# A Perceiver block on one NeuronCore: its last stage turned so that features lie on partitions

## The chip, the cores and the metric

The kernel runs on one core of one Trainium2 chip. Its time is the device time of one execution in microseconds (us). Three executions are at hand, and their median is what counts. Matrix products run on TensorE (PE; the loading of its stationary operand is called PEld), elementwise work on VectorE (DVE), ScalarE (ACT) and GpSimd (POOL), and SyncE (SP) issues most transfers.

## What is computed

The input `x` is 64 tokens of 128 features, and the context is 6272 rows of 128 features. All is float32.

```
xl = ln(x)
Kn = Vn = ln(ctx)*g1 + b1 ; Qn = ln(xl)*g1 + b1
q, k, v = Qn@wq, Kn@wk, Vn@wv            (16 heads of 64)
o = (q/|q|) @ (k/|k|).T @ v              (no softmax)
y = xl + o@wo + bo
y = y + gelu(ln(y)*g2 + b2 @ w1 + b1) @ w2 + b2
x1 = x + y
x2 = x1 + attn(ln(x1))                   (16 heads of 8, causal, decay gamma^i, no softmax)
out = x2 + 0.5*(silu(ln(ln(x2))*g @ fc1 + c1) @ fc2 + c2)
```

Here ln subtracts the mean over the 128 features and divides by sqrt(variance + 1e-5); fc1 and fc2 are int32 tables with a scale per column. Because there is no softmax, the sum over the context of k/|k| times v can be taken as one 128x1024 matrix G per core, and only the end of the kernel sees the 64 tokens.

## The kernel before, in words

The program is written out by hand: each engine has its own instruction list, semaphores order them, and nothing is scheduled automatically. An engine takes its list strictly in order.

**The loop over the context.** The context is cut into 49 tiles of 128 rows (`TILES`), in groups of four. For tile s, PE makes the keys (`keys`, six products of 512 columns from a high and a low part, L956 to L958) in one of two PSUM buffers `k_ps`. ACT squares them (L536), DVE sums the squares of each head (`head_sums`, L702), ACT takes the root (L545), DVE inverts it (L710) and multiplies the keys by it into `kn` (`normalise`, L718). ACT rounds `kn` to `kn_hi` (L521), POOL subtracts to get `kn_lo` (L415), and PE adds tile s-2 (`add_high`, L982, L986, L987) and the low part of s-3 (`add_low`, L995) to G in two PSUM banks. Keys of tile s wait until tile s-2 has been normalised. The last tile is added whole (`add_exact`, L969). From tile 40 on DVE has no context statistics left to make, so its list is, per tile, two sums, then twice an inverse and a normalise.

**The tail.** When G is done, ACT and DVE copy its halves (`gT`, L632 and L845), and PE multiplies each head by the folded value weights (L1079) and by the queries (L1090), which gives `oT`, the attention result with features on partitions. From there on the rows of PSUM are tokens: PE adds `oT` times `wo` to a residual (L1098), with tokens as the stationary columns, into `ps[0:64, bank, 0:128]`. Each of the three layer norms (`layernorm`, L834 to L841) is `bn_stats`, `bn_aggr`, a root on ACT of one number per token, an inverse, and a subtract-and-multiply to `t_hat`; PE turns `t_hat` (`hat_transpose`, L1103), and DVE brings it back with gain and shift as `hatT` (L859, L867, L897). `hidden` (L1114) makes the 512 hidden features in four products of 64 columns over a bias that `hidden_bias` (L1109) has put in PSUM; ACT applies Gelu or Silu in two halves (L643, L662); four products (L1132, L1177) come back to tokens. `residual` (L1072) puts what is to be added into PSUM ahead of them. Between the two MLPs lies the small attention (L1139 to L1163). `keep_clock` (L1001) multiplies zeros so that PE is not idle while others work. ACT loads a new function table (1.28 us) for Gelu, for the root again, and for Silu (`load_table`).

**POOL's tail.** After its last `kn_lo` POOL makes the decay table of the small attention and the scaled int weights `fc1_d` and `fc2_d` (`weight_extra`).

The two lines of the old tail to hold on to are these:

```
last = mm(ps[0:TOK, 6, 0:D], oT[:, c, :], wo_s[:, c, :], start=False, stop=(c == PAIRS - 1))
nc.tensor.transpose(ps[:, bank, 0:TOK], t_hat[:, n, :], ident[0:TOK, 0:TOK]).then_inc(hatT_ps, 1)
```

Of the kernel before, what the change touches and what calls it, by code (L numbers as in the profile page):

```python
# [23 lines left out]
ALU = mybir.AluOpType  # L24
ACT = mybir.ActivationFunctionType
AX_X = mybir.AxisListType.X
# [10 lines left out]
LATE = TILES - 8  # L37
X_AT, Q_AT, QT_AT, V_AT = 1, 8, 12, 16
# [32 lines left out]
def build_kernel(nc, x, ctx_rows, wq, wk, wv, wo, w1, w2, wqT, wkT, wvT, woT, fc1, fc2, cols_consts, rows,  # L71
                 chunk_select, bias_rows, out):
    ctx = ExitStack()
    with ctx:
# [58 lines left out]
        x_b2 = sb("x_b2", [TOK, D])  # L133
        xq = sb("xq", [TOK, D])
# [19 lines left out]
        eps_tile = sb("eps_tile", [P, 3])  # L154
# [5 lines left out]
        x1_r = sb("x1_r", [TOK, D])  # L160
        t_bn = sb("t_bn", [TOK, 3, 9])
        t_mv = sb("t_mv", [TOK, 3, 2])
        t_std = sb("t_std", [TOK, 3, 2])
        t_r = sb("t_r", [TOK, 3, 2])
        t_hat = sb("t_hat", [TOK, 3, D])
        hatT = sb("hatT", [P, 3, P])
        h1 = sb("h1", [P, MC * TOK])
        x2_r = sb("x2_r", [TOK, D])
# [5 lines left out]
        u = sb("u", [TOK, D])  # L174
        x3_u = sb("x3_u", [TOK, D])
        fb_half = sb("fb_half", [TOK, D])
        x3_r = sb("x3_r", [TOK, D])
# [8 lines left out]
        misc = ps[:, 7, :]  # L186

# [76 lines left out]
        tbn_ready = sem("tbn_ready")  # L264
        tmv_ready = sem("tmv_ready")
# [3 lines left out]
        hatT_ps = sem("hatT_ps")  # L269
        hatT_ready = sem("hatT_ready")  # L270
# [3 lines left out]
        rest_ready = sem("rest_ready")  # L274
# [7 lines left out]
        t_eps = sem("t_eps")  # L282
# [83 lines left out]
        def _(pool):  # L366
# [6 lines left out]
            nc.gpsimd.memset(t_bn[:, :, 6:8], 0.0).then_inc(t_eps, 1)  # L373
            nc.gpsimd.memset(t_bn[:, 0:2, 8:9], D * EPS).then_inc(t_eps, 1)
            nc.gpsimd.memset(t_bn[:, 2:3, 8:9], D * EPS * EPS / (1.0 + EPS)).then_inc(t_eps, 1)
# [42 lines left out]
            def weight_extra(j):  # L418
# [6 lines left out]
                elif j == 1:  # L425
                    nc.gpsimd.tensor_scalar(fc2_f[:, :, :], fc2_q[:, :, :], -128.0, 1.0, ALU.add,
# [43 lines left out]
            for s in range(2, TILES):  # L470
# [13 lines left out]
                if s >= LATE:  # L484
                    residual_extra(s - LATE)
            for j in (4, 5, 6, 7, 0, 1, 2, 3):
                weight_extra(j)
# [3 lines left out]
        def _(act):  # L491
# [143 lines left out]
            for half in range(2):  # L635
                act.wait_ge(oT_ps, half + 1)
                nc.scalar.activation(oT[0:XD, 4 * half:4 * half + 4, :], ps[0:XD, 4 - 2 * half, 0:256],
                                     ACT.Copy).then_inc(oT_ready, 1)
            deviation(0)
            load_table(ACT.Gelu, 1)  # L640
            for half in range(2):
                act.wait_ge(h1_ps, half + 1)
                nc.scalar.activation(h1[:, 2 * TOK * half:2 * TOK * (half + 1)], ps[:, 7 - 4 * half, 0:2 * TOK],  # L643
                                     ACT.Gelu).then_inc(h1_ready, 1)
# [5 lines left out]
            for half in range(2):  # L650
# [3 lines left out]
                                     ps[at:at + 64, 1, 256 + at:320 + at].rearrange("p (j c e) -> p j c e", j=2, e=AD),  # L654
                                     ACT.Copy).then_inc(v_ready, 1)
            deviation(2)
            nc.scalar.activation(t_std[:, 2, 1:2], t_mv[:, 2, 1:2], ACT.Sqrt, bias=eps_c(2, TOK),
                                 scale=1.0).then_inc(t_std_ready, 1)
            load_table(ACT.Silu, 3)
            for half in range(2):  # L660
                act.wait_ge(h2_ps, half + 1)
                nc.scalar.activation(h2[:, 2 * TOK * half:2 * TOK * (half + 1)], ps[:, 7 - 4 * half, 0:2 * TOK],  # L662
                                     ACT.Silu).then_inc(h2_ready, 1)
# [3 lines left out]
        def _(dve):  # L667
# [57 lines left out]
            nc.vector.memset(eps_tile[:, 2:3], EPS - EPS * EPS / (1.0 + EPS)).then_inc(eps_ready, 1)  # L725
# [66 lines left out]

            def group_stats(group, places):
# [22 lines left out]
            for s in range(1, TILES):  # L816
# [13 lines left out]
                query_part(s)  # L830

            def layernorm(n, summed):

                nc.vector.bn_stats(t_bn[:, n, 0:6], summed).then_inc(tbn_ready, 1)  # L834
                dve.wait_ge(tbn_ready, n + 1)
                dve.wait_ge(t_eps, 3)
                nc.vector.bn_aggr(t_mv[:, n, :], t_bn[:, n, :]).then_inc(tmv_ready, 1)
# [3 lines left out]
                nc.vector.tensor_scalar(t_hat[:, n, :], summed, t_mv[:, n, 0:1], t_r[:, n, 0:1],  # L841
                                        ALU.subtract, ALU.mult).then_inc(hat_ready, 1)
# [6 lines left out]
            for half in range(2):  # L849
# [4 lines left out]
            dve.wait_ge(y1_ready, 1)  # L854
            layernorm(0, ps[0:TOK, 6, 0:D])
            dve.wait_ge(res_ready, 3)
            nc.vector.tensor_tensor(x1_r[:, :], ps[0:TOK, 6, 0:D], x_b2[:, :], ALU.add).then_inc(rest_ready, 1)
            dve.wait_ge(hatT_ps, 1)
            nc.vector.tensor_scalar(hatT[:, 0, 0:TOK], ps[:, 5, 0:TOK], col[:, 2:3], col[:, 3:4],  # L859
                                    ALU.mult, ALU.add).then_inc(hatT_ready, 1)  # L860

            dve.wait_ge(y2_ready, 1)
            layernorm(1, ps[0:TOK, 0, 0:D])
            nc.vector.tensor_tensor(x2_r[:, :], ps[0:TOK, 0, 0:D], row[0:TOK, R_ABO:R_ABO + D], ALU.add).then_inc(rest_ready, 1)

            dve.wait_ge(hatT_ps, 2)
            nc.vector.tensor_copy(hatT[:, 1, :].rearrange("p (a t) -> p a t", a=2),  # L867
                                  ps[:, 6, 0:TOK].unsqueeze(1).broadcast_to([P, 2, TOK])).then_inc(hatT_ready, 1)
# [7 lines left out]
                k_groups[:, :, :], ps[:, 5, 0:TOK].unsqueeze(1).broadcast_to([P, ROWG, TOK]), col[:, 7:8],  # L876
# [9 lines left out]
            nc.vector.tensor_copy(a_outT[:, :], ps[:, 6, 0:TOK]).then_inc(aoT_ready, 1)  # L886

            dve.wait_ge(y3_ready, 1)
            layernorm(2, ps[0:TOK, 1, 0:D])
            dve.wait_ge(t_std_ready, 4)  # L890
            nc.vector.reciprocal(t_r[:, 2, 1:2], t_std[:, 2, 1:2]).then_inc(tr_ready, 1)
            dve.wait_ge(tr_ready, 4)
            nc.vector.tensor_scalar(u[:, :], ps[0:TOK, 1, 0:D], t_mv[:, 2, 0:1], t_r[:, 2, 1:2],
                                    ALU.subtract, ALU.mult).then_inc(u_ready, 1)
            dve.wait_ge(hatT_ps, 3)
            dve.wait_ge(gain_ready, 1)
            nc.vector.tensor_scalar(hatT[:, 2, 0:TOK], ps[:, 6, 0:TOK], fc_gain[:, :], col[:, 5:6],  # L897
                                    ALU.mult, ALU.add).then_inc(hatT_ready, 1)
            dve.wait_ge(u_ready, 1)
            nc.vector.tensor_tensor(x3_u[:, :], ps[0:TOK, 1, 0:D], u[:, :], ALU.add).then_inc(u_ready, 1)  # L900
            dve.wait_ge(u_ready, 2)
            nc.vector.tensor_tensor(x3_r[:, :], x3_u[:, :], fb_half[:, :], ALU.add).then_inc(rest_ready, 1)
            dve.wait_ge(y4_ready, 1)
            dve.wait_ge(rest_ready, 3)
            nc.vector.scalar_tensor_tensor(y_out[:, :], ps[0:TOK, 0, 0:D], 0.5, x3_r[:, :],
# [319 lines left out]
```

## Time and profile before

| | us |
|---|---|
| median of 3 executions | 187.2 (187.04 to 187.35) |
| the profiled execution | 187.18 |
| its span, first to last instruction | 185.1 |
| PE busy | 178.3 (96%) |
| DVE busy | 161.5 (87%) |
| ACT busy | 151.8 (82%) |
| POOL busy | 142.7 (77%) |
| last sum into G to the end of the program | about 23.5 |

The span is one execution seen by the hardware profiler. Between the profiled execution and its span lie 2.1 us that belong to no instruction. A busy share is of the span; matmul records overlap, so PE at 96% is not PE at its peak. The context loop takes about seven eighths of the span, the tail one eighth.

### The profile page before, as it was taken

The page shows a single profiled execution, that of the slowest core. Times are in us where ns is not written, and L with a number is a line of the kernel's source. Part 1 is how long each engine was busy: PE and PEld are TensorE (multiplying, and loading weights), DVE is VectorE, ACT ScalarE, POOL GpSimd, SP SyncE. Part 2 cuts the span into 40 slices and gives each one's busy share as a digit, 9 for nine tenths or more (in the row PEclk, how much of TensorE's full clock was granted, in tenths as well). Part 3 has the DMA queues.
Part 4 walks back from the last instruction along what each step waited for, and adds up shares of the span by engine and source line. Part 5 has one row for each costly group of instructions (what it writes and reads, how often), then busy time and mean ns, then how long its engine had stood idle before and what let it go on. Part 6 is the DMA issues. An engine that isn't in the chain of part 4 may idle for free.

```text
span 185.1 us, 3032 instructions
## 1 busy us (share of the span) xinstructions
PE 178.3 (96%) x871; PEld 131.2 (71%) x871; DVE 161.5 (87%) x457; ACT 151.8 (82%) x394; POOL 142.7 (77%) x137
## 2 busy tenths in 40 slices
PE   7899999999999999999999999999999999999894
PEld 2365665678887788878888888888788787586543
DVE  2899999999999899999999999999999999533560
ACT  3456799998999999999999999999898898226241
POOL 1327179989979989999999999999979989791000
PEclk9999999999999999999999999999999999999999
DMA  5899302001002020010010200000000000000000
GB/s 175 287 312 372 109 2 60 0 0 57 0 4 58 2 57 1 0 60 0 12 45 0 60 4 0 0 0 0 0 4 2 2 0 0 0 4 0 0 4 7
DMA packets 5904, 7.85 MB, mean 42 GB/s; under 512 B 496, under 2 KB 3576, under 8 KB 5888
## 3 DMA queue, kind: packets, MB, share of 16 engines
q1 hardware_dynamic: 5520, 7.11, 12.3%
q10 hardware_dynamic: 368, 0.56, 0.9%
q8 instruction: 7, 0.11, 0.3%
q14 instruction: 9, 0.07, 0.1%
HBM read 7.63 MB, written 0.03 MB: 41 GB/s over the span
## 4 chain that ended last, share of the span: by engine, by line
PE 68%; DVE 14%; ACT 8%; POOL 5%; DMA 2%; issue 2%; SPq 0%; POOLq 0%; ACTq 0%; DVEq 0%
PE ps L956 9%; PE ps L995 9%; PE ps L957 9%; PE ps L958 9%; PE ps L987 9%; PE ps L986 8%; PE ps L927 3%; DVE kn L718 3%; DVE n L702 3%; ACT kn_hi L521 3%; POOL kn_lo L415 3%; ACT k_sq L536 2%; DMA ctx_s<-in_ctx 2%; PE ps L982 2%; POOL z_lo L398 1%
## 5 line engine op out<-in xcount | busy, mean ns | idle before, releaser
L415 POOL TENSOR_TENSOR kn_lo<-kn,kn_hi 128x1024 fp32r<-128x1024 f32 (+1 forms) x45 | 103.5, 2310 | 6.2 <-ACT kn_hi L521 6.0
L718 DVE SCALAR_TENSOR_TENSOR kn<-rinv,ps 128x512 f32<-128x512 f32 x98 | 66.3, 677 | 1.7
L702 DVE TENSOR_REDUCE n<-k_sq 128x8 f32<-128x512 f32 x98 | 62.7, 679 | 1.7 <-ACT k_sq L536 1.3
L536 ACT ACTIVATE k_sq<-ps 128x512 f32<-128x512 f32 x98 | 53.8, 597 | 2.2 <-PE ps L958 0.8
L521 ACT ACTIVATE kn_hi<-kn 128x512 fp32r<-128x512 f32 x86 | 54.1, 637 | 1.3 <-DVE kn L718 0.2
L956 PE MATMUL ps<-wk_lo,zT_hi 128*128 128x512 f32 x96 | 40.3, 420 | 0.2 <-DVE zT_lo L695 0.2
L958 PE MATMUL ps<-wk_hi,zT_hi 128*128 128x512 f32 x96 | 37.9, 395 | 0.0
L957 PE MATMUL ps<-wk_hi,zT_lo 128*128 128x512 f32 x96 | 37.9, 395 | 0.0
L986 PE MATMUL ps<-kn_hi,z_lo 128*128 128x512 f32 x86 | 35.7, 416 | 0.1
L987 PE MATMUL ps<-kn_hi,z_hi 128*128 128x512 f32 x86 | 33.9, 394 | 0.0
L995 PE MATMUL ps<-kn_lo,z_hi 128*128 128x512 f32 x86 | 27.2, 395 | 0.0
L545 ACT ACTIVATE nrm<-n 128x8 f32<-128x8 f32 x98 | 20.8, 213 | 4.6 <-DVE n L702 4.6
L956 PEld LDWEIGHTS ps<-wk_lo,zT_hi 128*128 128x128 f32 x96 | 18.0, 188 | 6.9 <-issue 2.3
L958 PEld LDWEIGHTS ps<-wk_hi,zT_hi 128*128 128x128 f32 x96 | 18.0, 187 | 4.4
L957 PEld LDWEIGHTS ps<-wk_hi,zT_lo 128*128 128x128 f32 x96 | 18.1, 188 | 3.8 <-issue 0.4
L986 PEld LDWEIGHTS ps<-kn_hi,z_lo 128*128 128x128 f32 x86 | 16.1, 188 | 6.0 <-issue 1.3
L987 PEld LDWEIGHTS ps<-kn_hi,z_hi 128*128 128x128 f32 x86 | 16.2, 188 | 4.3 <-issue 1.0
L995 PEld LDWEIGHTS ps<-kn_lo,z_hi 128*128 128x128 f32 x86 | 16.1, 188 | 3.8
L710 DVE RECIPROCAL rinv<-nrm 128x8 f32<-128x8 f32 x98 | 18.8, 192 | 0.0
L529 ACT ACTIVATE z<-ctx_s,ln_c,ln_r 128x128 f32<-128x128 f32 x42 | 18.5, 496 | 0.0
L398 POOL TENSOR_TENSOR z_lo<-z,z_hi 128x512 fp32r<-128x512 f32 (+1 forms) x12 | 15.0, 1247 | 1.0
L670 DVE BATCH_NORM_STATS2 bn<-ctx_s 128x6 f32<-128x128 f32 x49 | 11.7, 250 | 0.3 <-DMA ctx_s<-in_ctx 0.3
(162 smaller groups left out, 172.4 us busy)
## 6 DMA issues: line engine op xcount, KB each, us to landing
ctx_s<-in_ctx SPq DMA_DIRECT2D x11, 256.0 KB, 2.7
row<-in_rows SPq DMA_DIRECT2D x1, 832.0 KB, 6.2
wk_s<-in_wk ACTq DMA_DIRECT2D x2, 256.0 KB, 3.8
wv_s<-in_wv SPq DMA_DIRECT2D x1, 512.0 KB, 5.4
wq_s<-in_wq SPq DMA_DIRECT2D x1, 512.0 KB, 4.0
wo_s<-in_wo SPq DMA_DIRECT2D x1, 512.0 KB
w_s<-in_w SPq DMA_DIRECT2D x2, 256.0 KB, 4.0
fc_q<-in_fc SPq DMA_DIRECT2D x2, 256.0 KB, 4.4
```

Source lines behind the costliest of these rows:

```text
L415: nc.gpsimd.tensor_tensor(kn_lo[:, buf, at:INNER], kn[:, buf, at:INNER], kn_hi[:, buf, at:INNER].bitcast(F32), ALU.subtract).then_inc(kn_l ...
L521: nc.scalar.activation(kn_hi[:, buf, c], kn[:, buf, c], ACT.Copy).then_inc(kn_hi_ready[half], 1)
L536: nc.scalar.activation(k_sq[:, buf, half * HALF:(half + 1) * HALF], k_ps[buf][:, half, :], ACT.Square).then_inc(sq_ready, 1)
L545: nc.scalar.activation(nrm[:, buf, half * HH:(half + 1) * HH], n2[:, buf, half * HH:(half + 1) * HH], ACT.Sqrt).then_inc(nrm_ready, 1)
L702: nc.vector.tensor_reduce(n2[:, buf, half * HH:(half + 1) * HH], heads(k_sq[:, sq, :])[:, half * HH:(half + 1) * HH, :], AX_X, ALU.add).th ...
L718: nc.vector.scalar_tensor_tensor(heads(kn[:, buf, :])[:, h, :], rinv[:, buf, h].unsqueeze(2).broadcast_to([P, HH, XD]), 1.0 / TINY, k_ps[k ...
L956: mm(o, hi, wk_lo[:, c], start=True, stop=False)
L957: mm(o, lo, wk_hi[:, c], start=False, stop=False)
L958: mm(o, hi, wk_hi[:, c], start=False, stop=True).then_inc(k_ready, 1)
L986: mm(o, z_lo[:, slot, place, :], kn_hi[:, buf, c], start=False, stop=False)
L987: mm(o, z_hi[:, slot, place, :], kn_hi[:, buf, c], start=False, stop=False)
L995: last = mm(o, z_hi[:, slot, place, :], kn_lo[:, buf, c], start=False, stop=False)
```

## The change

From `oT` on, everything keeps features on partitions, in `xT = ps[:, 6, 0:64]`.

- **Mean by centred weights.** The mean over the features is taken out ahead of time: `wo`, `w2` and the small attention's output weights have their mean over the output columns subtracted (`wo_c`, `w2_c`, `woa_c`), and so have the three additive rows (`centred`). DVE makes the row sums of the weights inside the context loop, after tiles 42, 43, 44 and 45 (`weight_means`), and centres the rows after the loop, ahead of its copy of G. POOL subtracts the means after its last `kn_lo`, ahead of the decay table.
- **Variance by PE.** ACT (DVE for the second norm) squares `xT`, PE multiplies by a matrix of 1/128 (`variance`), ACT takes the root of 128x64 numbers, DVE inverts them (128x128 in the third norm, which needs two different roots) and multiplies `xT` by them into `hatT`. `bn_stats`, `bn_aggr`, `t_hat` and the transposes are gone. The shift of the norm is multiplied through the weights and added by `hidden_bias`, which now has four products more.
- **Raw sums.** The last residual needs the sum that is not centred, so a second accumulator `rawT` receives the same products with the plain weights (`raw_y1`, and one product after each later stage).
- **Two column blocks.** Products that give 64 tokens are made as two products of 64 stationary columns, into partitions 0 to 63 and 64 to 127 (`product`).
- `keep_clock` in the tail becomes `hold_clock`, of 256 columns.

```diff
+W_AT = TILES - 7
...
-                    nc.gpsimd.tensor_scalar(fc2_f[:, :, :], fc2_q[:, :, :], -128.0, 1.0, ALU.add,
+                    nc.gpsimd.tensor_scalar(fc2_f[:, :, :], fc2_q[:, :, :], -128.0, 0.5, ALU.add,
...
+            pool.wait_ge(w_mean_ready, 1)
+            centre_wo(0)
+            centre_wo(1)
...
+            nc.gpsimd.tensor_tensor(w2_c[:, :, :], w2_s[:, :, :],
...
+            def squares(n, count):
+                act.wait_ge(y1_ready if n == 0 else y3_ready, count)
+                nc.scalar.activation(ln_sq[:, n, :], xT, ACT.Square).then_inc(ln_sq_ready, 1)
+
             def deviation(n):
-                act.wait_ge(tmv_ready, n + 1)
-                nc.scalar.activation(t_std[:, n, 0:1], t_mv[:, n, 1:2], ACT.Sqrt).then_inc(t_std_ready, 1)
+                act.wait_ge(var_ps, n + 1)
+                if n < 2:
+                    nc.scalar.activation(t_std[:, n, 0:TOK], varT[:, 0:TOK], ACT.Sqrt, bias=eps_c(0),
+                                         scale=1.0).then_inc(t_std_ready, 1)
+                else:
+                    nc.scalar.activation(t_std[:, n, :], varT, ACT.Sqrt).then_inc(t_std_ready, 1)
...
+            def weight_means(s):
...
+                if s in (W_AT, W_AT + 1):
+                    half = s - W_AT
+                    c = slice(half * PAIRS // 2, (half + 1) * PAIRS // 2)
+                    nc.vector.tensor_reduce(w_sum[:, c], wo_s[:, c, :], AX_X, ALU.add).then_inc(w_sum_ready, 1)
...
+            dve.wait_ge(res_ready, 3)
+            terms = (xl_bo[:, :], x_b2[:, :], row[0:TOK, R_ABO:R_ABO + D])
+            for n, term in enumerate(terms):
+                nc.vector.bn_stats(c_bn[:, n, :], term).then_inc(c_bn_ready, 1)
...
+            def inverse_deviation(n, width=TOK):
                 dve.wait_ge(t_std_ready, n + 1)
-                nc.vector.reciprocal(t_r[:, n, 0:1], t_std[:, n, 0:1]).then_inc(tr_ready, 1)
+                nc.vector.reciprocal(t_r[:, n, 0:width], t_std[:, n, 0:width]).then_inc(tr_ready, 1)
...
+            def product(into, weights, x, start=False, stop=False):
+
+                for at in (0, TOK):
+                    last = mm(into[at:at + TOK, :], weights[:, at:at + TOK], x, start=start, stop=stop, skip_group_check=True)
+                return last
+
+            def hold_clock(products):
+                for _ in range(products):
+                    mm(ps[:, 2, 256:512], zeros[:, 0:P], zeros[:, 0:256], start=True, stop=True, skip_group_check=True)
...
+            def hidden_bias(n, weights, beta):
+
+                for half in range(2):
+                    at = (n * MC + 2 * half) * TOK
+                    mm(hid_ps[half], biasT[:, :], sel[:, at:at + 2 * TOK], start=True, stop=False, skip_group_check=True)
+                for c in range(MC):
+                    product(hid_ps[c // 2][:, (c % 2) * TOK:(c % 2 + 1) * TOK], weights[:, c * P:(c + 1) * P],
+                            col[:, beta:beta + 1].broadcast_to([P, TOK]))
...
+            hidden_bias(0, w1_s, 3)
...
+            raw_y1(0, 4)
+            pe.wait_ge(ones_ready, 3)
+            variance(0)
+            raw_y1(4, PAIRS)
+            hold_clock(3)
+            pe.wait_ge(hat_ready, 1)
             hidden(w1_s, 0, h1_ps)
...
+            hold_clock(7)
```

Three places show how the instruction lists move.

DVE's list in the context loop at the end of tile 42, before (`kn<-rinv,ps` is the normalise, `n<-k_sq` the head sums of the next tile):

```order
L710 RECIPROCAL rinv<-nrm 128x8
L718 SCALAR_TENSOR_TENSOR kn<-rinv,ps 128x512
L710 RECIPROCAL rinv<-nrm 128x8
L718 SCALAR_TENSOR_TENSOR kn<-rinv,ps 128x512
L702 TENSOR_REDUCE n<-k_sq 128x8 x2
```

and now:

```order
L763 RECIPROCAL rinv<-nrm 128x8
L771 SCALAR_TENSOR_TENSOR kn<-rinv,ps 128x512
L763 RECIPROCAL rinv<-nrm 128x8
L771 SCALAR_TENSOR_TENSOR kn<-rinv,ps 128x512
L852 TENSOR_REDUCE w_sum<-wo_s 128x4
L755 TENSOR_REDUCE n<-k_sq 128x8 x2
```

A sum over 512 elements of `wo` stands between the normalise of one tile and the head sums of the next; tiles 43 and 44 have one such row each too, and tile 45 a smaller one and a multiplication.

PE's list from the queries' product (L1090 before, L1164 now) to the first hidden layer, before:

```order
L1090 MATMUL ps<-qnT,m_s 64x64 x16
L1098 MATMUL ps<-wo_s,oT 64x128 x8
L1109 MATMUL ps<-sel,biasT 128x128 x2
L1001 MATMUL ps<-zeros 128x512 x4
L1103 MATMUL ps<-cst_col,t_hat 128x64
L1001 MATMUL ps<-zeros 128x512
L1114 MATMUL ps<-hatT,w_s 128x64 x4
```

and now (`w_s` is `w1_s`, `ones_d` the 1/128 matrix of the variance):

```order
L1164 MATMUL ps<-qnT,m_s 64x64 x16
L1172 MATMUL ps<-sel,biasT 128x128 x2
L1141 MATMUL ps<-cst_col,w_s 64x64 x8
L1141 MATMUL ps<-oT,wo_c 64x64 x16
L1136 MATMUL ps<-cst_col,x_raw 128x64
L1141 MATMUL ps<-oT,wo_s 64x64 x8
L1141 MATMUL ps<-ln_sq,ones_d 64x64 x2
L1141 MATMUL ps<-oT,wo_s 64x64 x8
L1146 MATMUL ps<-zeros 128x256 x3
L1141 MATMUL ps<-hatT,w_s 64x64 x8
```

The bias products have moved from behind the output projection to in front of it, and a turned row and four raw products (eight instructions on `wo_s`, two to a product) stand between the projection and the variance.

PE's list from the small attention's last product (L1157, now L1248) on, before:

```order
L1157 MATMUL ps<-scores,v_slots 32x64 x8
L1072 MATMUL ps<-x_r,cst_col 64x128
L1163 MATMUL ps<-attn_w,a_outT 64x128
L1109 MATMUL ps<-sel,biasT 128x128 x2
L1001 MATMUL ps<-zeros 128x512 x3
L1103 MATMUL ps<-cst_col,t_hat 128x64
L1001 MATMUL ps<-zeros 128x512
L1114 MATMUL ps<-hatT,fc_d 128x64 x4
```

and now:

```order
L1248 MATMUL ps<-scores,v_slots 32x64 x8
L1172 MATMUL ps<-sel,biasT 128x128 x2
L1141 MATMUL ps<-cst_col,fc_d 64x64 x8
L1141 MATMUL ps<-a_outT,woa_c 64x64 x2
L1141 MATMUL ps<-a_outT,attn_w 64x64 x2
L1257 MATMUL ps<-eps_row,ones_row 128x128
L1146 MATMUL ps<-zeros 128x256
L1260 MATMUL ps<-ln_sq,ones_d 128x128
L1146 MATMUL ps<-zeros 128x256 x5
L1141 MATMUL ps<-hatT,fc_d 64x64 x8
```

Again the bias stands in front of the output projection, and a raw product, an epsilon product and one product of zeros stand ahead of the variance.

## Rows read from the trace of the kernel before

**Rows 1.** Stretches (us): PE, PEld, DVE, ACT, POOL busy (instructions), clock, DMA share, GB/s.

```profile
142.00:151.00 9.00, 9.00 (x44) 7.03 (x43) 8.69 (x19) 7.58 (x20) 8.38 (x7) 1.00 0.00 1
...
171.60:178.00 6.40, 5.90 (x41) 3.22 (x41) 3.52 (x12) 0.73 (x4) 0.00 (x0) 1.00 0.01 3
```

**Rows 2.** Timeline of DVE at the loop's end: start, us, line [idle before <-releaser].

```profile
144.48 0.69 DVE L718 SCALAR_TENSOR_TENSOR kn<-rinv,ps 128x512 f32<-128x512 f32 x1
145.24 1.28 DVE L702 TENSOR_REDUCE n<-k_sq 128x8 f32<-128x512 f32 x2
...
156.91 1.27 DVE L702 TENSOR_REDUCE n<-k_sq 128x8 f32<-128x512 f32 x2
158.10 0.19 DVE L710 RECIPROCAL rinv<-nrm 128x8 f32<-128x8 f32 x1
...
159.16 0.69 DVE L718 SCALAR_TENSOR_TENSOR kn<-rinv,ps 128x512 f32<-128x512 f32 x1
161.70 0.69 DVE L845 COPY gT<-ps 128x512 f32<-128x512 f32 x1 [1.85 <-PE ps L969]
```

**Rows 3.** Timeline at the loop's end: POOL's last kn_lo, PE's last sums into G.

```profile
157.74 1.28 POOL L415 TENSOR_TENSOR kn_lo<-kn,kn_hi 128x512 fp32r<-128x512 f32 x1 [0.75 <-ACT kn_hi L521]
...
159.78 1.88 PE L969 MATMUL ps<-kn,z 128*128 128x512 f32 x4
```

**Rows 4.** Groups by line and shape: total busy us, mean ns of one | idle before.

```profile
L710 DVE RECIPROCAL rinv<-nrm 128x8 f32<-128x8 f32 x98 | 18.8, 192 | 0.0
L681 DVE RECIPROCAL ln_r<-ln_std 128x4 f32<-128x4 f32 x11 | 1.8, 168 | 0.0
L839 DVE RECIPROCAL t_r<-t_std 64x1 f32<-64x1 f32 x3 | 0.5, 155 | 0.8 <-ACT t_std L628 0.8
L867 DVE COPY hatT<-ps 128x128 f32<-128x128 f32 x1 | 0.3, 291 | 0.2 <-PE ps L1103 0.2
L886 DVE COPY a_outT<-ps 128x64 f32<-128x64 f32 x1 | 0.2, 224 | 0.4 <-PE ps L1157 0.4
...
L624 ACT ACT_TABLE_LOAD x2 | 2.6, 1283 | 0.0
L643 ACT ACTIVATE h<-ps 128x128 f32<-128x128 f32 x2 | 0.6, 278 | 0.8 <-PE ps L1114 0.8
```

**Rows 5.** The chain of waits in the tail, in order of time: start us, us, what.

```profile
162.45 0.69 PE ps L1079 x16
...
164.58 1.93 PE ps L1098 x16
166.51 0.64 PE ps L1109 x4
...
168.76 1.10 PE ps L1114 x8
...
170.22 0.32 PE ps L1001
...
171.60 0.30 DVE t_bn L834
...
173.69 0.45 PE ps L1139 x2
...
175.17 1.13 PE ps L1149 x4
...
177.95 0.30 DVE t_bn L834
...
180.14 1.10 PE ps L1114 x8
181.25 0.22 PE ps L1001
181.47 1.03 PE ps L1177 x8
182.52 0.28 DVE y_out L905
```

More of the change, by code:

```diff
@@ L133, in build_kernel @@
         x_b2 = sb("x_b2", [TOK, D])
+        x_rows = sb("x_rows", [TOK, 2, D])
+        x_raw = sb("x_raw", [TOK, D])
+        c_bn = sb("c_bn", [TOK, 3, 6])
+        c_mv = sb("c_mv", [TOK, 3, 2])
+        centred = sb("centred", [TOK, 3, D])
+        w_sum = sb("w_sum", [P, PAIRS + MC + 1])
+        w_mean = sb("w_mean", [P, PAIRS + MC + 1])
+        wo_c = sb("wo_c", [P, PAIRS, D])
+        w2_c = sb("w2_c", [P, MC, D])
+        woa_c = sb("woa_c", [P, D])
+        ones_d = sb("ones_d", [P, P])
+        eps_row = sb("eps_row", [1, 2, TOK])
         xq = sb("xq", [TOK, D])
@@ L638, in _ @@
                                      ACT.Copy).then_inc(oT_ready, 1)
+            squares(0, 1)
             deviation(0)
@@ L1068, in _, with turned @@
             add_exact(TILES - 1, final=True)
-            def residual(bank, rest):
-                mm(ps[0:TOK, bank, 0:D], ident[0:TOK, 0:TOK], rest[:, :], start=True, stop=False)
+            def turned(into, rows, start, stop):
+                mm(into, rows, ident[0:TOK, 0:TOK], start=start, stop=stop, skip_group_check=True)
+            def product(into, weights, x, start=False, stop=False):
[5 more added lines that the diff above has]
+                    mm(ps[:, 2, 256:512], zeros[:, 0:P], zeros[:, 0:256], start=True, stop=True, skip_group_check=True)
             pe.wait_ge(wv_ready, 2)
@@ L1082, in _ @@
                 last.then_inc(m_ready, 1)
-            pe.wait_ge(res_ready, 3)
-            residual(6, xl_bo)
+            pe.wait_ge(centred_ready, 1)
+            turned(xT, centred[:, 0, :], True, False)
             pe.wait_ge(qnT_ready, 1)
@@ L1092, in _, with hidden, variance @@
                 last.then_inc(oT_ps, 1)
-            pe.wait_ge(in_tail_w, 16 * 7)
+            def hidden_bias(n, weights, beta):
[5 more added lines that the diff above has]
+                            col[:, beta:beta + 1].broadcast_to([P, TOK]))
+            def hidden(weights, n, done):
+                for c in range(MC):
+                    last = product(hid_ps[c // 2][:, (c % 2) * TOK:(c % 2 + 1) * TOK], weights[:, c * P:(c + 1) * P],
+                                   hatT[:, n, 0:TOK], stop=(c % 2 == 1))
+                    if c % 2 == 1:
+                        last.then_inc(done, 1)
+            def variance(n):
+                pe.wait_ge(ln_sq_ready, n + 1)
+                product(varT[:, 0:TOK], ones_d, ln_sq[:, n, :], start=True, stop=True).then_inc(var_ps, 1)
+            pe.wait_ge(in_bias, 16)
+            pe.wait_ge(in_pool_w, 48)
+            hidden_bias(0, w1_s, 3)
             for half in range(2):
+                pe.wait_ge(wo_c_ready, half + 1)
                 pe.wait_ge(oT_ready, half + 1)
```

236 lines of the change are left out of this document (125 added, 111 removed).

## The prediction

> **What bounds the kernel now.** I read the stretches first. In the last third of the context loop PE is busy without a gap at the full clock (1.00, the 2.4 GHz level), but DVE is busy 8.69 of 9 us too [rows 1]: two engines are full, and the reader is to see that work given to DVE there has no room of its own. The timeline of DVE shows how little. Two head sums hold it for 1.19 us (156.91 to 158.10), so one sum of 512 elements is 0.60. A normalise is followed by the next sums 0.60 later when DVE is behind (0.69 with its end overlapped), and 0.76 later where it waits for squares (144.48 to 145.24) [rows 2]. There are three such gaps of 0.1 to 0.2 us from tile 43 on, 0.4 us together. After its last normalise DVE is free from 159.8 to 161.7, 1.9 us, because it waits for PE's last sums into G [rows 2].
>
> In the tail I read the chain of waits in order of time, since there every step waits for the one before. Its marks are the copy of G (161.70), the three norms' starts (166.55, being the end of the output projection; 171.60; 177.95), the first product behind each (168.76, 173.69, 180.14), the small attention's scores (175.17) and the output (182.52) [rows 2, 5]. So the norms take 2.21, 2.09 and 2.19 us, and the whole tail to the output 20.8.
>
> **The loop and the centred rows.** The change puts on DVE three sums of 512 elements, 1.8 us, and one of 128 with a dependent multiplication of 13 columns, which I take as 0.4 (0.2 for the sum, 0.2 for waiting on its result, from the nearest small row, the 0.19 inverse [rows 2]). Of these 2.2 us the 0.4 of gaps is taken up; 1.8 remain, and DVE has no later slack to give them back. Then come nine small instructions for the centred rows, of 0.15 to 0.3 us each [rows 4, 5] with ends that overlap: 1.5 us. The copy of G can then start at 159.8 + 1.8 + 1.5 = 163.1. By the other way round, `kn_lo` of tile 47 ends at 159.0 + 1.8 = 160.8 (it follows the late normalise through ACT), and PE then needs its low product (0.23) and the last sums (1.9) [rows 3]: 163.0. Both say **+1.4**. The bounds: +1.0, if the small multiplication and the subtractions overlap more, and +1.9, if the gaps are not taken up. POOL's new work, three subtractions of 512 columns near 1.28 [rows 3] and some 1.8 us of smaller ones, pushes the decay table and the int weights back by 5.7 us; they end near 174.5 and are first waited for near 176 and 179, so I cost them at nothing. If that cover went, decay would hold the small attention.
>
> **How PE's pieces are priced.** (a) A product in two column blocks: L1079 has that shape today, 16 records in 0.69 with 0.22 for the last to land, 0.029 a record; a product is four records, 0.12. The old forms cost 0.11 to 0.12 a record at two records a product (L1098, L1114, L1132 by L1177) [rows 5]. (b) A change of shape: one product of 512 zeros costs 0.32 behind another shape and 0.22 behind its own, and the two bias products cost 0.64 for four records [rows 5], so a change is 0.10 for one record and 0.15 to 0.2 for a pair. A single product of another shape is then 0.3 to 0.36. (c) A product of 256 zeros is 0.11, half of 0.22.
>
> **The inverse.** It was of one number per token, 155 ns. Now it is of 64, 64 and 128 columns. The rows give 168 ns for 4 columns and 192 for 8: 6 to 6.5 ns a column [rows 4], against 1 ns a column for a copy (291 for 128 columns, 224 for 64) [rows 4]. I take 6.5: 0.56, 0.56 and 0.97 us. The low bound is the copy's slope, 0.22, 0.22 and 0.28. The Trainium skill, "VectorE: DVE Perf Modes", section "First, the fixed hardware budget", says that a reciprocal is an iterated divide with a repeat count of 8; taken as eight cycles of that page's 0.96 GHz it would be 8.3 ns a column, an estimate, and the sum would end 0.5 us higher. The trace has no wide inverse to say.
>
> **The tail, stage by stage, against 20.8 us.**
> - Copy of G to first norm: PE's row that opens `xT` has a new shape (+0.15). The bias (0.64) and its four products (0.66 with the change) now stand ahead of the projection; 0.4 of that falls into PE's wait for `oT`. The projection falls from 1.93 to 32 records, 1.15. Sum +0.3.
> - Norm 1: ACT's square is near 0.25 (278 ns for 128 columns [rows 4]) and would be ready 0.32 after the projection, but the variance product stands behind the raw row and four raw products, so it lands at 1.12. Then the root 0.35 (near 278 ns [rows 4], an added bias and the hand-overs), the inverse 0.59, the multiply 0.34, 0.06 to PE: 2.46 against 2.21, +0.25.
> - Hidden layer to second norm: hidden 0.46 to its last record, a turned row 0.36, seven products of zeros 0.86, `w2_c` 0.66, landing 0.27: 2.6 against 2.84, -0.2. Gelu's second half is ready by about 1.0, so PE's queue is the limit, and behind it the table (1.28 [rows 4]) ends just in time.
> - Norm 2: two DVE instructions (0.5), the variance behind four raw products and one of zeros, root, inverse 0.59, multiply: 2.24 against 2.09, +0.15.
> - Queries to scores: a row more on PE, +0.1.
> - Scores to third norm: the second bias group, 0.64 + 0.66, stands between the attention's last product and the output projection, where the copy of its result needs only 0.3 or so, less the old residual's pair: +0.6.
> - Norm 3: the raw product, the epsilon pair and one of zeros delay the variance to 1.02; root of 128 columns 0.32, inverse 1.0, multiply 0.34: 2.73 against 2.19, +0.55.
> - Hidden layer to output: hidden is shorter, but a row, four products of zeros and two changes stand ahead: +0.15.
>
> The tail's sum is 0.3 + 0.25 - 0.2 + 0.15 + 0.1 + 0.6 + 0.55 + 0.15 = **+1.9**. With +1.4 the profiled execution's 187.18 us becomes 190.5; that execution stands 0.02 below the median of 187.2, so the forecast is 190.4.
>
> **The rivals.**
> 1. *The fillers are free*: what PE is given besides the chain (bias products, raw sums, zeros) lies in waits and delays nothing. Then the stages lose 1.1 in the first, 0.5 in norm 1, 1.0 behind it, 0.1 in norm 2, 0.2 before the scores, 0.7 before norm 3, 0.3 in it and 0.6 at the end: 4.5 less, 185.9, faster than before. It decides from about 3.3 of these 4.5. For it: PE is busy 5.90 of 6.40 us in the second part of the tail already [rows 1], part of it with zeros, of which the chain shows only 0.22 or 0.32 at a time [rows 5]. Against it: PE takes its list in order, and the bias stands ahead of the projection, not behind it. 10%.
> 2. *The wide inverse costs a copy's slope*: -0.34, -0.34, -0.69, so 189.0. Against it stand the 98 and 11 inverses of rows 4. 15%.
> 3. *DVE's debt is paid in full and the inverse is dearer still*: the gaps are not taken up (+0.5) and each column costs more than 6.5 ns (up to +0.4): 191.3. 15%.
> 4. *TensorE's clock falls in the tail*, since norms 1 and 3 now leave PE without work for about 1 us and more behind their zeros. It was 1.00 there [rows 1]; at the 1.2 GHz level some 3 us of PE's records on the path would double: 193.5. 5%.
> 5. *The loop takes the sums for nothing*, since keys and `kn_hi` have 1 to 2 us of lead: +0.4 instead of +1.4, 189.4. Against it: DVE itself is the full engine. 5%.
>
> **How the numbers follow.** The forecast as worked out has 50%, 190.4. Cases 2 and 5 pull down to 189, case 3 up to 191.3; the pricing of some fifteen changes of shape can be off by half a microsecond either way. The range 188.3 to 191.8 leaves out case 1 and case 4 and a little on each side. A measurement tells 0.2% (0.4 us) from no change. Faster has case 1 nearly whole, 0.09; same the part of it that hides only three quarters, 0.05; slower the rest, 0.86.
>
> **What would show it.** In the changed profile DVE's normalise of tile 48 should end near 161.6 and the copy of G start near 163.1, with DVE's own subtractions right ahead of it or PE's sums as releaser. The inverse of 64 columns should read about 0.56 and the one of 128 about 0.97. Sixteen records of hidden should span 0.7. The first variance should start behind a turned row and four raw products on PE, with ACT's square long done; the third norm should start about 2.6 us later than 177.95, and the output come near 185.8. The forecast is wrong if the projection starts as soon as `oT` is there, if the variance products start 0.3 after each norm's start, or if the copy of G comes before 162.7.

## The result and the profile after

The changed kernel takes 191.37 us (median of 4 executions, 191.18 to 191.56) against 187.27 (187.04 to 187.4) for the kernel before on the same chip: ratio 1.0217, 95% interval 1.0204 to 1.0229. The forecast was 190.4, the range 188.3 to 191.8. The profiled execution took 191.56, span 189.4; its clock is 1.00 throughout.

The timeline of DVE in the changed kernel, one sum of tile 44 and then from the tile of the last sum to the copy of G (columns as in [rows 2]):

```profile
149.40 0.68 DVE L854 TENSOR_REDUCE w_sum<-w_s 128x4 f32<-128x512 f32 x1
...
152.24 0.69 DVE L771 SCALAR_TENSOR_TENSOR kn<-rinv,ps 128x512 f32<-128x512 f32 x1
152.85 0.28 DVE L856 TENSOR_REDUCE w_sum<-attn_w 128x1 f32<-128x128 f32 x1
153.16 0.87 DVE L859 TENSOR_SCALAR w_mean<-w_sum 128x13 f32<-128x13 f32 x1
153.94 1.26 DVE L755 TENSOR_REDUCE n<-k_sq 128x8 f32<-128x512 f32 x2
...
161.89 0.69 DVE L771 SCALAR_TENSOR_TENSOR kn<-rinv,ps 128x512 f32<-128x512 f32 x1
162.50 0.28 DVE L905 BATCH_NORM_STATS2 c_bn<-xl_bo 64x6 f32<-64x128 f32 x1
...
163.30 0.53 DVE L911 TENSOR_SCALAR centred<-xl_bo,c_mv 64x128 f32<-64x128 f32 x1
163.75 0.49 DVE L911 TENSOR_SCALAR centred<-x_b,c_mv 64x128 f32<-64x128 f32 x1
164.16 0.49 DVE L911 TENSOR_SCALAR centred<-row,c_mv 64x128 f32<-64x128 f32 x1
164.58 0.67 DVE L920 COPY gT<-ps 128x512 f32<-128x512 f32 x1
```

And POOL's timeline in the same stretch:

```profile
148.13 2.43 POOL L439 TENSOR_TENSOR kn_lo<-kn,kn_hi 128x1024 fp32r<-128x1024 f32 x1 [0.70 <-ACT kn_hi L566]
151.58 2.42 POOL L439 TENSOR_TENSOR kn_lo<-kn,kn_hi 128x1024 fp32r<-128x1024 f32 x1 [1.02 <-ACT kn_hi L566]
...
161.71 2.04 POOL L513 TENSOR_TENSOR wo_c<-wo_s,w_mean 128x512 f32<-128x512 f32 x2
163.71 0.45 POOL L521 TENSOR_TENSOR x_rows<-xl_bo,x_b 64x128 f32<-64x128 f32 x1
164.12 0.45 POOL L522 TENSOR_TENSOR x_rows<-fb_half,row 64x128 f32<-64x128 f32 x1
```

Read the two together. A multiplication of 13 columns takes DVE 0.87 us; it ends at 154.03, and POOL's `kn_lo` at 154.00. The first subtraction ends at 163.83 and POOL's `wo_c` at 163.75, the next at 164.24 and 164.65, each 0.08 after one of POOL's ends (164.16, 164.57). DVE shows no gap here, and yet much of this time is waiting, as run 1 will show: of the 0.87 only 0.17 is the multiplication. The sums (TENSOR_REDUCE) show no such stretch: the one at 149.40, beside the `kn_lo` of 148.13, takes 0.68, and so does a head sum at 150.59, at a time when POOL does nothing.

PE's last sums into G, in the same stage:

```profile
162.14 1.88 PE L1032 MATMUL ps<-kn,z 128*128 128x512 f32 x4
```

They end at 164.02. So the copy waits for DVE's own list, which ends at 164.65, some 0.6 us after PE. PE's end is late too, since `kn_lo` follows DVE's late normalises.

The inverses, by line and shape, to set beside [rows 4]:

```profile
L916 DVE RECIPROCAL t_r<-t_std 128x64 f32<-128x64 f32 x2 | 1.1, 554 | 4.0 <-ACT t_std L678 4.0
L916 DVE RECIPROCAL t_r<-t_std 128x128 f32<-128x128 f32 x1 | 1.0, 953 | 2.4 <-ACT t_std L681 2.4
```

The chain of waits in the tail, to set beside [rows 5]:

```profile
165.31 0.69 PE ps L1153 x16
165.99 0.36 PE ps L1136 x2
166.35 1.08 PE ps L1164 x32
167.43 0.64 PE ps L1172 x4
168.07 1.55 PE ps L1141 x48
169.62 0.36 PE ps L1136 x2
169.98 0.76 PE ps L1141 x20
...
172.03 0.69 PE ps L1141 x16
172.72 0.36 PE ps L1136 x2
173.08 0.87 PE ps L1146 x7
173.95 1.08 PE ps L1141 x32
...
180.38 0.64 PE ps L1172 x4
181.02 0.85 PE ps L1141 x24
...
183.07 0.96 DVE t_r L916
...
184.40 0.69 PE ps L1141 x16
...
185.30 0.55 PE ps L1146 x4
185.84 1.03 PE ps L1272 x8
186.90 0.28 DVE y_out L969
```

PE stands in the chain nearly from end to end, with work that no step of the chain needs at that moment: bias products (L1172), rows turned (L1136), raw products (part of L1141), zeros (L1146). Where the old tail waited for DVE and ACT, the new one waits for PE's list.

| term | predicted | measured |
|---|---|---|
| copy of G later (161.70 to 164.58) | +1.4 | +2.9 |
| copy of G to ACT's square at 169.66 | +0.3 | +0.23 |
| norm 1 | +0.25 | +0.16 |
| hidden layer to norm 2 | -0.2 | -0.26 |
| norm 2 | +0.15 | +0.14 |
| queries to scores | +0.1 | +0.10 |
| scores to norm 3 | +0.6 | +0.60 |
| norm 3 | +0.55 | +0.41 |
| hidden layer to output | +0.15 | +0.12 |

The span grows by 4.3 (185.1 to 189.4): 2.9 ahead of the copy of G and 1.5 behind it, by rounding. Of the 2.9, some 0.27 is there by tile 42 already (its second normalise starts at 141.90 against 141.63), ahead of any work of the change; 0.2 of it is there with the landing of `cst_col` (4.16 against 3.97). It is of the single execution: the profiles of the runs below have the same normalise anywhere from 141.49 to 142.06, the latest in run 4, which is nearly the kernel before. Where places in two profiles are compared below, the difference without this offset is given too.

### The profile page after: what moved, and what is told of

It is laid out like the page before. It is cut to its first block, busy times and chain, and to the rows that moved or that the text cites. A ratio compares the mean times of both kernels' runs of the same rounds, so it can differ in the third digit from the quotient of the medians.

```text
span 189.4 us, 3347 instructions
## 1 busy us (share of the span) xinstructions
PE 179.6 (95%) x1024; PEld 133.5 (70%) x1024; DVE 164.4 (87%) x459; ACT 152.1 (80%) x395; POOL 147.9 (78%) x144
## 4 chain that ended last, share of the span: by engine, by line
DVE 52%; ACT 23%; PE 13%; issue 5%; POOL 3%; DMA 2%; SPq 0%; ACTq 0%; POOLq 0%
DVE kn L771 19%; DVE n L755 17%; ACT kn_hi L566 8%; ACT k_sq L581 7%; DVE rinv L763 5%; PE ps L1141 3%; DVE bn L723 3%; ACT nrm L590 2%; DMA ctx_s<-in_ctx 2%; ACT z L574 2%; ACT zT_hi L560 2%; DVE mv L728 1%; POOL kn_lo L439 1%; DVE t_r L916 1%; ACT zT_lo L561 1%
```

## The experiments

Theory P: PE takes its list in order, so each piece ahead of a step costs its own length. Theory A: on DVE at the loop's end the sums cost their length, and the small instructions wait for POOL as well. Each run is compared with the kernel before on its own chip; the changed kernel, at ratio 1.0217, would be 191.5 there (191.3 to 191.4 for runs 9 to 12).

**1. The small multiplication behind the loop.**

```
-                    dve.wait_ge(w_sum_ready, 4)
-                    nc.vector.tensor_scalar(w_mean[:, :], w_sum[:, :], 1.0 / D, None, ALU.mult).then_inc(w_mean_ready, 1)
...
+            dve.wait_ge(w_sum_ready, 4)
+            nc.vector.tensor_scalar(w_mean[:, :], w_sum[:, :], 1.0 / D, None, ALU.mult).then_inc(w_mean_ready, 1)
             dve.wait_ge(res_ready, 3)
```

> The 13-column multiplication w_mean of the changed kernel moves from DVE's list in tile 45 to behind the loop. It took 0.87 us there and ended with POOL's kn_lo. Theory A (DVE waits for POOL to let go of SBUF): behind the loop POOL is waiting for w_mean and runs nothing, so the multiplication takes under 0.25 us, the last normalise ends 0.8 us sooner, and the time falls by 0.4 to 0.8 us, to about 190.8. Rival B (the multiplication itself costs 0.8 us): it takes 0.8 us there too, and the time stays at 191.4. Under both the three subtractions stay at 0.4 to 0.5 us each if POOL runs beside them.

Measured: 191.38, ratio 1.0203 (1.0186 to 1.022, one execution at a lower clock left out), so about 0.2 less, which the intervals don't tell from nothing, and less than the 0.4 to 0.8 expected. Its DVE timeline:

```profile
160.79 0.69 DVE L771 SCALAR_TENSOR_TENSOR kn<-rinv,ps 128x512 f32<-128x512 f32 x1
161.40 0.17 DVE L900 TENSOR_SCALAR w_mean<-w_sum 128x13 f32<-128x13 f32 x1
...
162.28 0.48 DVE L911 TENSOR_SCALAR centred<-xl_bo,c_mv 64x128 f32<-64x128 f32 x1
162.69 1.07 DVE L911 TENSOR_SCALAR centred<-x_b,c_mv 64x128 f32<-64x128 f32 x1
163.69 0.48 DVE L911 TENSOR_SCALAR centred<-row,c_mv 64x128 f32<-64x128 f32 x1
164.10 0.67 DVE L920 COPY gT<-ps 128x512 f32<-128x512 f32 x1
```

```profile
161.64 2.04 POOL L513 TENSOR_TENSOR wo_c<-wo_s,w_mean 128x512 f32<-128x512 f32 x2 [1.00 <-DVE w_mean L900]
```

With POOL idle the same instruction takes 0.17 instead of 0.87, and the last normalise starts 1.10 earlier (0.89 without the offset at tile 42). But POOL's two subtractions, 1.02 each from 161.64, now lie over DVE's: they end near 162.66 and at 163.68, and the first two of DVE at 162.76 and 163.76. The wait moved to the next instruction of its kind, and the copy of G starts only 0.48 earlier (0.27 without the offset). One of the four executions, the profiled one, took 194.24. The stretches of its PE show why:

```profile
179.00:180.00 1.00, 0.80 (x18) 1.00 0.00 0
180.00:181.00 1.00, 1.00 (x14) 0.76 0.00 0
181.00:182.00 1.00, 1.00 (x21) 0.50 0.06 16
```

(columns: stretch, length, PE busy with its records, granted clock, DMA). From 180.5 on the clock is at its 1.2 GHz level, and the execution is 2.9 us longer than the others (191.05 to 191.46).

**2. Inverses of one column** (the other columns' inverses are left out, and the first column's value is used for all).

```
-                nc.vector.reciprocal(t_r[:, n, 0:width], t_std[:, n, 0:width]).then_inc(tr_ready, 1)
+                nc.vector.reciprocal(t_r[:, n, 0:1], t_std[:, n, 0:1]).then_inc(tr_ready, 1)
```

> The changed kernel with each of the three inverses made of one column only (0.15 us) and that column used for all tokens; all but one token's inverse is left out. Theory A (the wide inverse is on the path of every norm at 6.3 ns a column): 0.40 + 0.40 + 0.80 us less, 189.8. Rival B (PE's queue or ScalarE's table load ends each norm, so the inverse is partly covered): 0.8 us less or under, 190.6 or more.

Measured: 189.85, ratio 1.0127 (1.0112 to 1.0142): 1.7 less. The wide inverse lies on the path with its whole length, three times (0.40, 0.40 and 0.80 were expected).

**3. Both bias groups behind the variance products.**

```
-            pe.wait_ge(in_pool_w, 48)
-            hidden_bias(0, w1_s, 3)
...
             variance(0)
+            pe.wait_ge(in_pool_w, 48)
+            hidden_bias(0, w1_s, 3)
             raw_y1(4, PAIRS)
-            hold_clock(3)
```

(and the same for the second group, in place of `hold_clock(5)`; so eight products of zeros go as well, which stood behind the variance products, in waits of PE).

> The changed kernel with both groups of bias products moved from ahead of the output projection to behind the variance product of the same norm (first group in place of three products of zeros, second in place of five). Theory A (they delay the projection): the projection starts 1.0 us sooner in the first case and 0.7 in the second, some 0.3 us of the first is given back because the queue ahead of the hidden layer is then longer; 1.4 us less, 190.0. Rival B (the projection waits for the copies of oT and of the attention's result anyway): 0.3 us less or under.

Measured: 190.19, ratio 1.0168 (1.0132 to 1.0205): 1.3 less. The projection starts at 167.50, as `oT` is there, instead of behind the bias, and the attention's result meets a free PE. Three of the four executions took 190.17 to 190.20; the fourth, at a mean clock of 0.991, took 191.45.

**4. The kernel before with one part of the change:** its hidden products in two column blocks.

```
-                    last = mm(ps[:, 7 - 4 * (c // 2), (c % 2) * TOK:(c % 2 + 1) * TOK], weights[:, c * P:(c + 1) * P], hatT[:, n, 0:TOK],
-                              start=False, stop=(c % 2 == 1), skip_group_check=True)
+                    for at in (0, TOK):
+                        last = mm(ps[at:at + TOK, 7 - 4 * (c // 2), (c % 2) * TOK:(c % 2 + 1) * TOK],
+                                  weights[:, c * P + at:c * P + at + TOK], hatT[:, n, 0:TOK],
+                                  start=False, stop=(c % 2 == 1), skip_group_check=True)
```

> The kernel before with one part of the change alone: the four products of each hidden layer made in two column blocks of 64. Theory A (a record costs 0.029 us so, against 0.11): each hidden layer ends 0.4 us sooner, less 0.1 for a change of shape ahead of it, and Gelu and Silu follow; 0.5 to 0.7 us less than before, 186.6. Rival B (ScalarE's table or the zeros behind the layer end the wait): 187.2, no change.

Measured: 186.74, ratio 0.9963 (0.9948 to 0.9978): 0.7 less than before. Its last hidden layer, on PE:

```profile
180.17 0.69 PE L1115 MATMUL ps<-hatT,fc_d 128*64 128x64 f32 x16 [0.17 <-DVE hatT L897]
180.79 0.39 PE L1001 MATMUL ps<-zeros 128*128 128x512 bf16 x1
181.11 1.09 PE L1179 MATMUL ps<-fc_d,h 128*64 128x128 f32 x8
```

Sixteen records in 0.69 stand for eight in 1.10 [rows 5]; behind the other shape the zeros then cost 0.32 instead of 0.22. This part of the change is worth 0.7 us by itself.

**5. The raw products behind the variance products.**

```
-            raw_y1(0, 4)
             pe.wait_ge(ones_ready, 3)
             variance(0)
-            raw_y1(4, PAIRS)
+            raw_y1(0, PAIRS)
```

(and likewise in norms 2 and 3; of the zeros ahead of the variance there is one more in norm 2 and one fewer in norm 3, and four fewer stand behind it in norm 2).

> The changed kernel with the raw products (into rawT) put behind each variance product instead of ahead of it; the same products, all kept, with a few products of zeros fewer so that PE's sum of work stays. Theory P (PE takes its list in order, so whatever stands ahead of a variance product delays the norm): norm 1 loses 0.5 us, norm 2 0.1, norm 3 0.3, so about 0.9 us less than the changed kernel's 191.4: 190.5, ratio to the kernel before 1.017. Rival F (the filler lies in waits that exist anyway): no difference, 191.4, ratio 1.022.

Measured: 190.83, ratio 1.0181 (1.0162 to 1.0199): 0.7 less, where 0.9 was expected.

**6. Without eleven products of zeros.**

```
             turned(xT, centred[:, 1, :], False, False)
-            hold_clock(7)
...
             mm(y_ps, x3_uT[:, :], ident, start=True, stop=False, skip_group_check=True)
-            hold_clock(4)
```

> The changed kernel without the seven products of zeros ahead of the second norm's output product and without the four ahead of the last one (all else kept). Theory P: 0.75 us and 0.35 us go, less what Gelu's and Silu's second halves hold back, so 190.4 to 190.8, ratio 1.017 to 1.019. Rival C (the zeros buy the full clock: without them PE falls to the 1.2 GHz level in the tail, where the granted clock was 1.00): the records behind each place double, 2 us or more longer, 193 and above, with a granted clock near 0.5 in the profile of the tail.

Measured: 190.08, ratio 1.0142 (1.0125 to 1.0158): 1.5 less, more than expected, since the whole 0.87 and 0.55 of the two rows in the chain go and neither Gelu nor Silu holds PE up. The clock stayed at 0.999 to 1.0.

**7. The multiplication and the subtractions on ACT.**

```
+            nc.scalar.activation(w_mean[:, :], w_sum[:, :], ACT.Copy, scale=1.0 / D).then_inc(w_mean_ready, 1)
...
+            nc.scalar.activation(c_neg[:, :], c_mv[:, :, 0], ACT.Copy, scale=-1.0).then_inc(c_neg_ready, 1)
...
+                nc.scalar.activation(centred[:, n, :], term, ACT.Identity, bias=c_neg[:, n:n + 1],
+                                     scale=1.0).then_inc(centred_ready, 1)
```

> The changed kernel with the multiplication that makes w_mean and the three subtractions of the centred rows given to ScalarE, which is idle there, behind a negation of the three means; DVE keeps the sums and the statistics. Theory A (these four instructions of DVE wait for POOL, 0.7 us and 1.0 us of them is waiting, and in the run where the first alone was moved the next one paid): the copy of G starts at 163.3 instead of 164.6, 1.3 us less, 190.1, ratio 1.015. Rival L (the loop's three sums set the start of the tail through PE's last sums, and the rest only fills the wait): the copy of G starts at 164.1 or later as before, and the time stays within 0.5 of 191.4.

Measured: 190.73, ratio 1.0178 (1.0163 to 1.0194): 0.8 less, between the two. From DVE's timeline and then from ACT's:

```profile
162.87 0.69 DVE L924 COPY gT<-ps 128x512 f32<-128x512 f32 x1 [0.67 <-PE ps L1036]
```

```profile
162.78 0.38 ACT L691 ACTIVATE centred<-x_b,c_neg 64x128 f32<-64x128 f32 x1
163.07 0.39 ACT L691 ACTIVATE centred<-row,c_neg 64x128 f32<-64x128 f32 x1
163.36 0.57 ACT L695 ACTIVATE gT<-ps 128x512 f32<-128x512 f32 x1
```

DVE copies its half 1.71 us earlier (1.43 without the offset at tile 42) and now waits for PE, so its own list is worth at least that. But the first half of G is ACT's to copy, and I had put the subtractions ahead of that: it comes at 163.36. That the four instructions delayed DVE's copy is confirmed; my place for them on ACT was wrong.

**8. As 7, with the sums left out** (`w_sum` is set to zero once; the output weights aren't centred).

> As the last one, and with DVE's four sums over the output weights left out of the loop (w_sum is set to zero once at the start, so the output weights are not centred and the result is not the reference's). Theory A (DVE is full in the last third of the loop, so each sum of 0.60 us lies on the path): 1.6 to 1.8 us less than with them, 188.4, ratio to before 1.006, the last normalise starting near 159.2. Rival 5 of the prediction (the loop takes the sums for nothing): as the last one, 190.1.

Measured: 189.25, ratio 1.0099 (1.0084 to 1.0114): 1.5 less than run 7. Three sums of 0.60 and one of 0.2, less the gaps of 0.4, would be 1.6: they are paid nearly in full, and rival 5 is out.

**9. All moves together:** runs 3, 5 and 6, and run 7 with the subtractions behind ACT's copy; all of the computation kept. The raw products of norm 1 go still further back, behind the variance product of norm 2, and of the 28 products of zeros in the tail only two are left.

> The changed kernel with all the moves that the runs so far paid for, nothing of its work left out: the small multiplication and the subtractions on ScalarE, but behind its copy of G's first half this time (in the run with them ahead of it that copy started at 163.36, with DVE idle for 0.67 us before its own at 162.87); both bias groups, the raw sums and the raw residual row put where PE waits for a norm; the eleven products of zeros ahead of the two output products gone. Theory P and A (every piece ahead of a step of the chain costs its own time): 2.0 (centring) + 1.3 (bias groups) + 0.5 (raw in norm 1) + 1.4 (zeros) + 0.3 (norms 2 and 3) = 5.5 us less than 191.5: 186.0, ratio 0.993. Rival W (the waits they are moved into are too short, or the next engine takes over: Gelu's table, POOL's weights, the clock): half of it comes back, 188.5 and above, ratio over 1.005.

Measured: 187.46 (186.32 to 187.88, 12 executions), ratio 0.9998 (0.9979 to 1.0017). The twelve fall into two groups by their mean granted clock: five at 0.998 to 1.0 took 186.32 to 187.00, seven at 0.991 or below 187.38 to 187.88. The profiled one is of the latter (0.986). Its PE:

```profile
176.00:177.00 1.00, 0.54 (x19) 1.00 0.00 0
...
179.00:180.00 1.00, 0.84 (x24) 1.00 0.00 0
180.00:181.00 1.00, 1.00 (x20) 0.58 0.00 0
181.00:182.00 1.00, 1.00 (x6) 0.50 0.00 0
```

The five at the full clock have a median of 186.7, so there the moves are worth 4.6 us (5.5 expected), and the clock takes back 1.1 in more than half of the executions. From the start of the third norm's multiply to the output's copy this profile needs 3.32 us (179.42 to 182.74), the next run's, at 1.00, 2.36 (179.07 to 181.43). Up to the fall the two profiles hardly differ: in each stretch of 1 us from 172 to 180 PE is busy to the same share within 0.02.

**10. Half of the sums behind the copy of G** (otherwise as 9).

```
-                elif s == W_AT + 2:
-                    nc.vector.tensor_reduce(w_sum[:, PAIRS:PAIRS + MC], w2_s[:, :, :], AX_X, ALU.add).then_inc(w_sum_ready, 1)
...
             nc.vector.tensor_copy(gT[:, HALF:INNER], ps[:, 1, :]).then_inc(gT_hi_ready, 1)
+            nc.vector.tensor_reduce(w_sum[:, PAIRS:PAIRS + MC], w2_s[:, :, :], AX_X, ALU.add).then_inc(w_sum_ready, 1)
```

> As the last one, and with the sums over w2 and over the attention's output weight moved from DVE's loop to its idle time behind the copy of G (DVE idles for 1.7 us there); the two sums over wo stay in the loop. Theory A (a sum in the loop costs its whole length, 0.60 us and 0.2, since DVE is full): 0.6 to 0.8 us less, 185.3, ratio 0.989. Rival: the loop's end is set by POOL and PE's last sums once half of the sums is gone, and the later w2_c holds the hidden layer's output: no gain, 186.0 or more.

Measured: 186.18 (185.58 to 186.96, 11 executions), ratio 0.995 (0.993 to 0.9969). Six executions at the full clock took 185.58 to 186.18, five at 0.991 took 186.76 to 186.96. Between like ones it is 0.7 to 0.9 less than run 9, as theory A says.

**11. The kernel before with run 4's products and four products of zeros fewer.**

> The kernel before with the hidden products in two column blocks (as in the run that gave 0.996) and four of its products of zeros gone: one of the four ahead of the first transposed hat, the one ahead of each hidden layer's output, the one ahead of the attention's values. Theory P: 0.2 + 0.3 + 0.3 + 0.2, so 0.7 to 1.0 us less than that run's 186.7: 185.9, ratio 0.992. Rival C (the zeros hold the clock): PE's tail falls to the 1.2 GHz level in some or all executions, 188 or more.

Measured: 186.03 (185.77 to 186.36), ratio 0.9929 (0.9913 to 0.9946), clock 0.998 to 1.0 in all six. It is as fast as run 10 (the two intervals overlap), without any of the rest of the change.

**12. As 10, with three products of zeros in PE's waits.**

```
+            mm(ps[:, 7, 256:512], zeros[:, 0:P], zeros[:, 0:256], start=True, stop=True, skip_group_check=True)
             pe.wait_ge(v_ready, 2)
...
+            hold_clock(2)
             pe.wait_ge(woa_c_ready, 1)
```

> The last version of the changed kernel (sums over w2 late) with three products of zeros put back, not ahead of a step of the chain but into PE's own waits in the small attention: one where it waits 0.18 us for the scores, two where it waits 0.44 us for the copy of the attention's result. In the two versions before, the mean granted clock of an execution was either 0.998 to 1.0 or 0.991 and below, the latter 1 us longer, and a profile of the former kind of 0.986 shows the clock at the 1.2 GHz level from 180.4 on, 4 us after these gaps. Theory C (it is these gaps, left by moving the bias group out of them, that cost the clock later): all executions at 0.998 or above, median 185.9 (185.6 to 186.2, as the executions of that version at the full clock), ratio 0.992. Rival: the zeros cost their own length again as elsewhere and the clock still falls in half of the executions: 186.3 or more, with executions of 186.9 among them.

Measured: 186.06 (185.73 to 186.81, 7 executions), ratio 0.9947 (0.9928 to 0.9966). Four at 1.0 took 185.73 to 186.06, so the zeros are free there; but three were still at 0.991 and took 186.8. Theory C falls: these gaps alone don't decide the clock. The other 23 products of zeros that run 9 left out were not put back, so whether they do is not tested.

## Why the prediction held, and where it did not

**The loop and the centred rows** is the step that failed: +1.4 was forecast, +2.9 came, and some 0.27 of that is the single execution's. "I take as 0.4 (0.2 for the sum, 0.2 for waiting on its result, from the nearest small row" was 1.09: the multiplication took 0.87, since it came to lie over POOL's `kn_lo`. The "nine small instructions for the centred rows ... 1.5 us" took 2.08, of which the three subtractions 1.28, over three of POOL's instructions that the change itself had put there. I priced DVE's small instructions as if POOL's did not touch them, and POOL's new work only by what waits for its results; both prices were paid by DVE. `kn_lo` is POOL's work of before, so the larger part, 0.70 of waiting, comes from where the multiplication was put and not from what POOL was given. How much of the subtractions' 1.28 is waiting stays open, as no run has them on DVE with POOL idle. The price of the sums in the same term was right: 0.60 each, gaps taken up (runs 8 and 10). The second way of reckoning in that term, by `kn_lo` of tile 47 and PE's last sums (163.0), missed by less, as the centred rows are not in it: PE's sums end at 164.02, or 163.75 without the offset. In run 7, where the multiplication has left DVE, it comes out: PE's sums release the copy at 162.87. With +2.9, or +2.6 without the offset, the term lies outside its own bounds of +1.0 to +1.9.

The Trainium skill, "SBUF — State Buffer", section "Who interferes with whom", has the mechanism: copies, casts and `tensor_scalar` of VectorE may take a pair of ports that it shares with GpSimd, for the whole instruction, and whoever comes second is fully blocked; `tensor_reduce` never is, and ScalarE waits for no one. The trace agrees: 0.87 against 0.17 for the same multiplication with POOL busy and idle, sums at 0.68 beside `kn_lo` as without it, ACT's subtractions at 0.38 to 0.40 beside POOL's. That it is the port and not another resource is that page's word; the runs show that the delay is tied to POOL's instructions, by their ends, and that ACT doesn't have it.

**The tail** was forecast at +1.9 and measured at +1.5. Each stage came within 0.14 of its term, with its sign; norm 3 was sized 0.14 too high, norm 1 0.09, the first stage 0.07. The inverse is 6.3 ns a column (0.55 and 0.95 for 64 and 128, taken as 0.56 and 0.97), which puts rival 2 out; removing it gave 1.7 (run 2). The bias groups cost 1.3 (run 3) and the raw products 0.7 (run 5).

**The total** was 1.0 us too low: the first term 1.5 too low (1.2 without the execution's own offset), the tail 0.4 too high. It lay inside the range by luck in part: the range had room for other causes, this one was not in it, and the tail's error took back some of it. Of the signs, the normalise of tile 48 ends at 162.58 instead of 161.6, the copy of G starts at 164.58 instead of 163.1 with DVE's subtractions right ahead of it as foreseen, and the third norm starts 3.85 later instead of 2.6; none of the three signs of a wrong forecast came.

**The rivals.** Rival 1 (fillers are free) is refuted four times, by runs 3, 5, 6 and 9: what stands ahead costs its length. Rival 3 stood at 191.3, where the result is, but for another cause: it wanted untaken gaps and a dearer inverse, and the gaps were taken and the inverse was no dearer. Rival 4, the clock, didn't come in the changed kernel's four executions, but such a fall and its price are real: in one of run 1's four, the clock fell between the attention's scores and norm 3 and cost 2.9, where I had reckoned 3.1. That PE's waits in the norms are the reason is not shown: the other three executions of run 1 are of the same program, with mean clocks of 1.00. With fewer products on PE (runs 9, 10 and 12) the mean clock was lower in half of the executions, at 1.1 us or less, and in one of run 3's four, which took 1.3 longer; the one profile of runs 9, 10 and 12 that has it shows the fall in the last hidden layer. What decides between the two in one and the same program is left open; run 12 was a try at it and missed.

**Where the gain went.** The change saves 0.4 in each hidden layer and 0.8 in the projection, and loses the transposes of three hats. Against that it puts 1.7 of inverse, 1.3 of bias, 0.7 of raw products and 1.4 of zeros on the path of the tail, and ahead of it 1.5 of sums and at least 1.4 of multiplication and subtractions for DVE's copy (run 7), of which 0.70 is measured as waiting for POOL. With the same arithmetic in another order and 26 products of zeros fewer (run 10) it is 1.1 us faster than before; the one part that pays at once, taken alone with a few zeros less (run 11), gives 1.2 with far less of a change.

## What to carry to other kernels

Before giving work to an engine that nobody waits for, ask what its neighbour does at that moment: here DVE, which was full, waited for POOL twice, in the loop beside work that POOL had always done and behind it beside work that the change had given to POOL. Of what is put on an in-order queue "beside" the chain, count each piece against the wait that it must fit into, and place it behind the step that the chain needs, not ahead; eleven products of zeros are as dear as any other eleven. And take a change apart before judging it: of this one, a part of four lines made the old kernel faster by itself.

## What was not expected of the hardware

A DVE multiplication of 13 columns took 0.87 us beside POOL's subtraction and 0.17 with POOL idle, and DVE's subtractions of 128 columns each ended 0.08 to 0.10 us after one of POOL's instructions did. Each of three programs (runs 9, 10 and 12) has executions of two kinds, 0.9 to 1.1 us apart, with the same instructions and mean granted clocks of 0.998 and above or, but for one of 0.986, 0.991; in the profile of that one the clock stood at 1.00 up to 180.1 us and at the 1.2 GHz level from there to the end.
